# Attention with a gated channel mix: the last block's weights applied tile by tile, its last two tiles finished one by one, the first block's statistics in halves

**Profile.** How to read it: one execution, slowest core, us unless ns; L and a number is a source line. 1 busy time by engine, 2 the same in 40 slices (tenths; PEclk the granted TensorE clock), 3 DMA queues, 4 the chain that set the end, 5 groups by cost and what they waited for, 6 DMA issues and landing times.

```text
span 367.5 us, 6730 instructions
## 1 busy us (share of the span) xinstructions
PE 355.4 (97%) x2463; PEld 324.5 (88%) x2463; DVE 255.5 (70%) x561; ACT 238.9 (65%) x454; POOL 208.8 (57%) x238
## 2 busy tenths in 40 slices
PE   8999999999999999999999899999999999999985
PEld 6787888998999888799997789999999999999964
DVE  3679799597666886668169777768748588584455
ACT  2344536975697467696655763875657787788663
POOL 3011350767659454597745383626746599599951
PEclk9999999999999999999999999999999999999999
DMA  8600000000020003002000000200000000000001
GB/s 238 191 2 1 2 0 3 0 3 1 30 86 2 1 2 114 3 4 89 24 3 0 2 0 30 87 0 3 2 29 23 8 3 2 29 30 0 30 29 59
DMA packets 11938, 10.66 MB, mean 29 GB/s; under 512 B 1921, under 2 KB 11906, under 8 KB 11906
## 3 DMA queue, kind: packets, MB, share of 16 engines
q1 hardware_dynamic: 10544, 10.23, 8.8%
q10 hardware_dynamic: 1362, 0.01, 0.2%
HBM read 6.04 MB, written 4.19 MB: 28 GB/s over the span
## 4 chain that ended last, share of the span: by engine, by line
PE 79%; DVE 10%; POOL 5%; ACT 3%; issue 2%; ACTq 0%; DVEq 0%
PE W L725 16%; PE W L728 15%; PE W L729 15%; PE O L883 8%; PE O L885 8%; PE O L884 8%; PE W L759 3%; POOL mix_lo L331 2%; DVE mix L643 2%; DVE peak L600 1%; DVE x_in L621 1%; DVE stats L623 1%; PE O L908 1%; PE B L855 1%; PE B L864 1%
## 5 line engine op out<-in xcount | busy, mean ns | idle before, releaser
L325 POOL TENSOR_TENSOR p_lo<-st,p_hi 128x512 fp32r<-128x512 f32 (+1 forms) x79 | 90.7, 1166 | 49.1 <-ACT p_hi L372 48.6
L883 PE MATMUL O<-v_hi,p_hi 128*128 128x258 f32 x272 | 78.1, 287 | 0.0
L885 PE MATMUL O<-v_hi,p_lo 128*128 128x258 f32 x272 | 76.8, 282 | 0.0
L884 PE MATMUL O<-v_lo,p_hi 128*128 128x256 f32 x272 | 76.5, 281 | 0.0
L600 DVE TENSOR_TENSOR peak<-peak,W 128x512 f32<-128x512 f32 (+3 forms) x70 | 42.2, 602 | 43.1 <-ACT st L372 42.4
L372 ACT ACTIVATE st<-W 128x512 f32<-128x512 f32 (+1 forms) x79 | 42.0, 538 | 43.8 <-PE W L729 43.4
L728 PE MATMUL W<-xT_lo,kT_hi 128*128 128x512 f32 (+2 forms) x188 | 65.8, 350 | 0.0
L725 PE MATMUL W<-xT_hi,kT_hi 128*128 128x512 f32 (+2 forms) x188 | 64.7, 344 | 1.0 <-DVE v_lo L512 0.8
L729 PE MATMUL W<-xT_hi,kT_lo 128*128 128x512 f32 (+2 forms) x188 | 63.3, 336 | 0.0
L372 ACT ACTIVATE p_hi<-st 128x512 fp32r<-128x512 f32 (+1 forms) x79 | 45.5, 576 | 12.9 <-PE O L885 10.7
L408 ACT ACTIVATE st<-st 128x512 f32<-128x512 f32 (+1 forms) x79 | 44.9, 568 | 12.1 <-DVE st L612 12.0
(11 more groups left out here) (133 smaller groups left out, 771.6 us busy)
## 6 DMA issues: line engine op xcount, KB each, us to landing
out_dram<-gate SPq DMA_DIRECT2D x15, 256.0 KB, 2.2
x_in<-in_L_attn_y_all_dram SPq DMA_DIRECT2D x7, 512.0 KB, 4.1
x_in<-in_L_attn_y_all_dram SPq DMA_DIRECT2D x4, 128.0 KB, 3.7
h_row<-in_L_attn_Wk_dram SPq DMA_DIRECT2D x1, 256.0 KB, 3.3
h_row<-in_L_attn_Wq_dram SPq DMA_DIRECT2D x1, 256.0 KB, 3.7
st<-in_L_attn_Wv_dram SPq DMA_DIRECT2D x1, 256.0 KB, 3.9
st<-in_L_attn_Wo_dram SPq DMA_DIRECT2D x1, 256.0 KB, 4.4
mix<-in_L_ffn_W_k_dram SPq DMA_DIRECT2D x1, 256.0 KB, 5.6
```

Source lines behind the costliest of these rows:

```text
L325: g.tensor_tensor(p_lo[:, u % NP, r], score_tile(u), p_hi[:, u % NP, r].bitcast(f32), ALU.subtract)\
L883: mm(o[:, 0:VW], p_hi[:, u % NP, w], v_hi[:, j + b, :], start=j + b == 0, stop=False)
L884: mm(o[:, 0:C], p_hi[:, u % NP, w], v_lo[:, j + b, :], start=False, stop=False)
L885: last = mm(o[:, 0:VW], p_lo[:, u % NP, w], v_hi[:, j + b, :], start=False, stop=end)
```

**Timings so far.**

| what | value |
| --- | --- |
| median time of three executions | 369.13 us |
| the profiled execution's own time | 369.37 us |
| its span in the trace | 367.5 us |
| TensorE busy | 355.4 us (97%) |
| VectorE, ScalarE, GpSimd busy | 255.5, 238.9, 208.8 us |
| granted clock of TensorE, mean of the span | 0.999 |
| TensorE busy from 27 to 300 us | 269.32 of 273 us |
| TensorE busy from 350 to 360, from 360 to 367.5 us | 8.10, 3.68 us |
| last tile's gate and sum (VectorE) end at | 365.34 us |

**Reference program.**

```
x = x + softmax(mask((LN(x) Wq + bq)(LN(x) Wk + bk)^T / 16)) (LN(x) Wv + bv) Wo + bo
h = LN(x);  h_prev = h one row later (zeros first)
r = sigmoid((mu_r h + (1 - mu_r) h_prev) W_r^T)
k = (mu_k h + (1 - mu_k) h_prev) W_k^T
x = x + r * (square(relu(k)) W_v^T)
```

**Change tried.** The last block's second group keeps its two query tiles in one group for the scores, but its products with the values are listed tile by tile: all eight steps for query tile 2, then all eight for query tile 3. Its weights no longer use the three `p_hi` and `p_lo` buffers: they go into the storage of the keys, `kT_lo` and `kT_hi`, once all scores are done. The last part of the channel mix becomes two parts of one tile each. Their `kk` product still takes a window of 256 columns; the scaled copies for r follow behind those for k; the square is written by ScalarE as the high part and, again, by VectorE as the whole value, and the sum with x stands behind each tile's gate. In the first block, loads, statistics, powers (the reciprocal roots) and normalisation go by halves of two tiles, the first product with the folded weights takes its input half by half, and fewer idle matmuls stand before it (1 for 4). All tables of slots are new, and the filler matmuls of the end (`WARM`) go from 4 and 3 to 0 and 1. The diff, cut to its core:

```diff
-    PARTS = [(G, 0, TG) for G in range(NG - 1)] + [(NG - 1, 0, TG // 2), (NG - 1, TG // 2, TG // 2)]
+    PARTS = [(G, 0, TG) for G in range(NG - 1)] + [(NG - 1, 0, TG // 2), (NG - 1, 2, 1), (NG - 1, 3, 1)]
...
-    def pair(K, i):
-        return (PARTS[K][0] * TG + PARTS[K][1]) // 2 + i
+    UNITS = [max(1, n // 2) for G, t0, n in PARTS]
+    SINGLE = [K for K, (G, t0, n) in enumerate(PARTS) if n == 1]
+    def unit(K, i):
+        return sum(UNITS[:K]) + i
+    def unit_tiles(K, i):
+        G, t0, n = PARTS[K]
+        return range(t0 + 2 * i, t0 + min(2 * i + 2, n))
...
+    WARM = (0, 1)
+    PV_AT = [5, 8, 10, 12, 21, 21, 22, 22, 22, 23, 23, 24, 26, 26, 26, 27, 28, 28, 28, 29, 29, 29, 30, 30, 41, 41, 41, 42, 42, 42, 42, 42, 42, 43, 43, 43, 44, 44, 46, 48, 50, 53, 55, 55, 57, 58, 58, 60, 60, 60, 62, 62, 68, 68, 69, 70, 71, 71, 72, 72, 72, 75, 75, 75, 90, 105, 106, 142, 151, 157, 157, 157, 157, 157, 157, 157, 157, 157, 157, 157, 179, 207, 208, 208, 208, 224, 225]
...
+    HT_AT = [(19, 22), (27, 28), (33, 35), (51, 52), (58, 58), (69, 69), (112, 115), (193, 197), (197, 207), (248, 268)]
+    MIX_AT = [(22, 22), (28, 28), (35, 38), (52, 52), (58, 58), (69, 72), (136, 136), (199, 205), (213, 226), (287, 352)]
+    KK_AT = [(24, 24), (30, 30), (40, 40), (54, 54), (61, 61), (72, 72), (155, 155), (212, 220), (232, 243), (394, 503)]
+    RR_AT = [(24, 24), (31, 32), (40, 41), (54, 55), (61, 61), (90, 140), (155, 167), (226,), (340,), (509,)]
+    FF_AT = [(27, 27), (33, 33), (41, 42), (57, 57), (67, 68), (112, 137), (179, 205), (358,), (373,), (511,)]
+    END = 512
+    FT_AT = [(-2,), (3,), (3,)]
+    IDLE = (6, 1, 5, 6, 1)
...
+    def seen(u):
+        return [(b, q) for b in range(WIDE[STEPS[u][0]]) for q in tiles_of(u, b)]
+    PRODUCTS = [(u, seen(u)) for u in range(FIRST[NJ - 1])]
+    for q in range(GROUPS[NJ - 1][1], GROUPS[NJ - 1][1] + GROUPS[NJ - 1][2]):
+        PRODUCTS += [(u, [bq for bq in seen(u) if bq[1] == q]) for u in range(FIRST[NJ - 1], NS)]
+    LEAD = 2
...
+    def weights_slot(u):
+        if u >= FIRST[NJ - 1]:
+            return max(PV_AT[u] - LEAD, MB_AT[NJ - 1][0] + 1)
+        return max(PV_AT[u - NP] + 1 if u >= NP else 0, MB_AT[STEPS[u][0]][0] + 1)
+    P_AT = [weights_slot(u) for u in range(NS)]
...
+    def ended(w):
+        u, some = PRODUCTS[w]
+        return [q for b, q in some if diagonal(u, b) == q]
+    DONE_IN = {s: [(w, p) for w in PV_IN[s] for p in ended(w)] for s in SLOTS}
...
+        def weights(u):
+            if u < FIRST[NJ - 1]:
+                return p_hi[:, u % NP, :], p_lo[:, u % NP, :]
+            i = u - FIRST[NJ - 1]
+            n = T // GW
+            c = slice((i % n) * GW, (i % n + 1) * GW)
+            return kT_lo[:, i // n, c], kT_hi[:, i // n, c]
         @block.sync
         def _(sp):
@@ -262,8 +300,8 @@
...
-                sp.dma_start(x_in[:, 0, t, :], y_t[:, t, :]).then_inc(x0_loaded[t], 16)
+            for i in range(2):
+                sp.dma_start(x_in[:, 0, 2 * i:2 * i + 2, :], y_t[:, 2 * i:2 * i + 2, :]).then_inc(x0_loaded[i], 16)
             sp.dma_start(raw_v, halves(wv)).then_inc(wv_loaded, 16)
             sp.dma_start(raw_o, halves(wo)).then_inc(wo_loaded, 16)
...
             def act_low(J, h):
                 r = span(J)
                 pool.wait_ge(act_high, KC * J + h + 1)
-                g.tensor_tensor(act_lo[:, h, r], act[:, h, r], act_hi[:, h, r].bitcast(f32), ALU.subtract).then_inc(act_split, 1)
+                whole = act[:, h, r]
+                if J in SINGLE:
+                    pool.wait_ge(single_squared, KC * SINGLE.index(J) + h + 1)
+                    whole = single(J, h)
+                g.tensor_tensor(act_lo[:, h, r], whole, act_hi[:, h, r].bitcast(f32), ALU.subtract).then_inc(act_split, 1)
             def add_x1(J, i):
...
             def hT_part(J, h):
                 G, r = PARTS[J][0], span(J)
                 sc.wait_ge(hT_ready, KC * J + h + 1)
-                if J > 0 and h == 0:
+                if J > 0 and h == 0 and r.start == 0:
                     sc.wait_ge(prev_ready, G + 1)
                     sc.wait_ge(mix_split, 2 * KC * J)
                     sc.wait_ge(act_split, KC * J)
                 if J == 0:
                     sc.wait_ge(ffn_ready, 3)
-                bank = bank_of("hT", J, h)
-                a.activation(hT[:, h, r.start + 1:r.stop + 1], bank[:, r], ACT.Copy)
-                for j, mu in ((h, MU_K), (KC + h, MU_R)):
-                    last = a.activation(mix[:, j, r], bank[:, r], ACT.Copy, scale=cols[:, mu, h:h + 1])
-                last.then_inc(mu_done, 1)
+                def scaled(j, mu, h):
+                    return a.activation(mix[:, j, r], bank_of("hT", J, h)[:, r], ACT.Copy, scale=cols[:, mu, h:h + 1])
+                a.activation(hT[:, h, r.start + 1:r.stop + 1], bank_of("hT", J, h)[:, r], ACT.Copy)
+                if J in SINGLE:
+                    scaled(h, MU_K, h).then_inc(mu_done, 1)
+                    if h == KC - 1:
+                        for i in range(KC):
+                            scaled(KC + i, MU_R, i).then_inc(mu_r_done, 1)
+                else:
+                    scaled(h, MU_K, h)
+                    scaled(KC + h, MU_R, h).then_inc(mu_done, 1)
...
-                a.activation(act[:, h, r], act[:, h, r], ACT.Square).then_inc(squared, 1)
-                sc.wait_ge(squared, n)
-                sc.wait_ge(k_ready, KC * (J + 1))
-                high(act_hi[:, h, r], act[:, h, r], act_high)
+                if J in SINGLE:
+                    sc.wait_ge(k_ready, KC * (J + 1))
+                    a.activation(act_hi[:, h, r], act[:, h, r], ACT.Square).then_inc(act_high, 1)
...
+                    dve.wait_ge(x0_loaded[t // 2], 16)
                 elif t == 0:
                     dve.wait_ge(x_loaded[G % NX], 16 * (G // NX + (G % NX > 0)))
                 v.bn_stats(stats[:, t, :], x_in[:, G % NX, t, :]).then_inc(stat1, 1)
-                if t == TG - 1:
-                    dve.wait_ge(stat1, TG * (G + 1))
-                    for u in range(TG):
...
+                    for u in range(t - 1 if G == 0 else 0, t + 1):
                         last = v.bn_aggr(mean_var[:, u, :], stats[:, u, :])
                     last.then_inc(var1_ready, 1)
             def ln1_apply(G, t):
-                if t == 0:
-                    dve.wait_ge(rstd1_ready, G + 1)
-                    if G > 0:
-                        dve.wait_ge(xT_ready, KC * G)
+                if G == 0 and t % 2 == 0:
+                    dve.wait_ge(rstd1_ready, t // 2 + 1)
+                elif t == 0:
+                    dve.wait_ge(rstd1_ready, G + 2)
+                    dve.wait_ge(xT_ready, KC * G)
                 v.tensor_scalar(xhat[:, t, :], x_in[:, G % NX, t, :], mean_var[:, t, 0:1], rstd[:, t:t + 1],
                                 ALU.subtract, ALU.mult).then_inc(xhat_done, 1)
                 if t == TG - 1:
@@ -611,11 +674,12 @@
                     dve.wait_ge(mb_ready, J + 1)
                 v.tensor_tensor(score_tile(u), score_tile(u), bank_b[:, cols_of(u)], ALU.subtract).then_inc(sub_done, 1)
...
+                if J in SINGLE and j >= KC:
+                    dve.wait_ge(mu_r_done, KC * SINGLE.index(J) + h + 1)
+                else:
...
             def mix_low(J, j):
...
+                low(act_lo[:, h, r], single(J, h), act_hi[:, h, r], last_act_split)
+            def single_square(J, h):
+                r = span(J)
+                dve.wait_ge(k_relu, KC * J + h + 1)
+                dve.wait_ge(hT_ready, KC * SINGLE[0])
...
+                rows = gate[:, tiles.start:tiles.stop, :].rearrange("p t c -> p (t c)")
+                v.scalar_tensor_tensor(rows, rows, 1.0, bank_of("ff", J, i)[:, 0:len(tiles) * C], ALU.add, ALU.mult).then_inc(ff_used, 1)
+                if J in SINGLE:
+                    G, t = PARTS[J][0], tiles.start
+                    dve.wait_ge(ff_used, n)
+                    v.tensor_tensor(gate[:, t, :], gate[:, t, :], x_in[:, G % NX, t, :], ALU.add).then_inc(last_out_ready, 1)
...
+                    elif stage == "kk" and n in SINGLE:
+                        single_square(n, i)
+                        if n == LAST and i == KC - 1:
+                            for h in range(KC):
+                                act_low(n, h)
...
-            def by_rows(dst, i, x_hi, x_lo, w_hi, w_lo):
-                for t in range(2 * i, 2 * i + 2):
+            def by_rows(dst, tiles, x_hi, x_lo, w_hi, w_lo):
+                for i, t in enumerate(tiles):
                     rows = slice(t * P, (t + 1) * P)
-                    last = product(dst[:, (t % 2) * C:(t % 2 + 1) * C],
+                    last = product(dst[:, i * C:(i + 1) * C],
                                    [(x_hi[:, k, rows], x_lo[:, k, rows], w_hi[:, k, :], w_lo[:, k, :]) for k in range(KC)])
...
                     pe.wait_ge(ffn_split, 3)
-                pe.wait_ge(mix_split, 2 * KC * J + KC)
+                if J == LAST:
```

(169 more changed lines are left out.)

88 lines of the change are left out of this document (41 added, 47 removed).

**After the run.** Faster: a run takes 1.1% less time than it did.

The changed kernel takes 365.28 us (median of four executions, 365.0 to 365.4) against 369.19 us of the kernel before beside it (368.93 to 369.31). The ratio is 0.9894, with a 95% interval of 0.9877 to 0.9911, so it is 3.9 us faster. The time lies in the range that was stated; most of the gain came from another place than was said.

The account below looks back on a forecast made before the run. The prediction took TensorE, busy for 97% of the span, to bound the kernel. Savings of 1.9 us net at the end and 0.9 us at the start gave 366.3 us, range 363.8 to 369.4.

Parts of the forecast that it names:

- the new tables: Slot tables of the whole kernel: they may move the time by 1 us either way.
- put the middle aside: From 27 to 300 us TensorE is busy for 269.32 of 273 us, so only the two ends count.
- The start: First block: power and normalisation overlap by halves, saving 0.9 us, passed on because TensorE is full afterwards.
- The end: Last tiles: 4.6 us less chain, against about 1.7 us of work moved ahead and about 1 us inside; net 1.9 us.
- The chain behind the last product: From VectorE's taking up the last products to the span's end: 4.6 us less, against about 1 us of added work.
- To the start of the power: In the last chain, the second tile's statistics drop out, so the power starts about 1.3 us sooner.
- from `kk` to `ff`: In the last chain, without one of three ScalarE passes per half, 3.95 us should become 2.7.
- from `ff` to the end: At the end of the last chain, the second tile's gate and sum go, about 0.9 us.
- From the power to `kk`: In the last chain, scaled copies for k alone, on half the columns, should save about 1.2 us.
- The 1 us charged for the tile before's work inside the chain: ScalarE and VectorE do the tile before's work inside the last tile's chain, costing about 1 us.
- The work moved ahead of the last product: `kk` of the pair before and a few products of the tile before move ahead, costing about 1.7 us.
- The danger that was named: Tile 2's burst of eight products outruns GpSimd's splits: TensorE loses about 4 us, time 370.3 us; chance of slower 0.15.

**Why the time was right and its reason only in part.**

**The main cause is the new order in the middle of the kernel.** Counted from start to start of its matmuls (each distance less the usual one for that width), TensorE lost 6.49 us between the first score matmul and 300 us before the change and 3.55 us after it: 2.94 of the 4.23 us by which the span fell. In the kernel before, it waited from 200 to 207 us three times for one of its three banks (behind the splits of values and the scaled copies of the channel mix); after the change no wait is listed from 180 to 240 us. There 3.90 us were gained, of which a new wait for VectorE's maxima near 78 us took back about 1.1. The changed kernel with the old slots of the middle took 368.87 instead of 365.28 us, and the kernel before with only the new slots took 367.65 instead of 369.43 us. The prediction allowed the new tables 1 us either way and no gain. The step of the prediction that failed was to put the middle aside because TensorE was busy for 269.32 of 273 us there. A matmul's record is longer than the step to the next one (0.28 against 0.12 us), so a gap loses more than it shows as idle, and up to 6.49 us were there to be had. So the time was near by luck in part: the statement had 1.9 us from the end and none from the middle, and the middle's 2.94 us stood in for an end that by the traces gave nothing.

**The start was predicted at 0.9 us and gave 1.2.** The first score matmul moved from 19.08 to 17.88 us, and with the start undone the changed kernel took 366.41 us, 1.13 us more, so it was passed on as was said. But the statement gave it all to the halves of the power and the normalisation. With four idle matmuls put back and the halves kept, the time was 365.83 us: the three idle matmuls are about 0.55 us of the gain, and halves the other 0.58 us (366.41 - 365.83); in the traces they move the first score matmul by 0.79 and 0.49 us.

**The end was predicted at 1.9 us net, and by the traces it nets nothing**: the chain behind the last product, from VectorE's taking it up to the end of the span, fell by 3.35 us, TensorE's work ahead of it rose by 1.66 us, and its lost time from 300 us on by 1.61 us, which leaves -0.08 us. By itself it made the kernel slower: with the old start and the old slots of the middle it took 369.7 against 369.22 us. Its terms, one by one:

- The chain behind the last product was to fall by 4.6 less 1 us; it fell by 3.35. To the start of the power 1.24 us (predicted 1.3), from `kk` to `ff` 0.90 us (1.25), from `ff` to the end 0.82 us (0.9), all near.
- From the power to `kk` 1.2 us were expected and 0.39 came. The split that `kk` needs ended at 354.81 us, but TensorE, in its order, still had products of the tiles before, and `kk` started at 356.12. The 1 us charged for the tile before's work inside the chain was there, but on TensorE more than on ScalarE and VectorE, which were named.
- The work moved ahead of the last product was 1.66 us (predicted 1.7): 12 products at 0.12 us and two transposes at 0.109.
- What the sum left out, and the step of it that failed, are new waits between 300 us and the last product: 1.84 us lost against 0.23. The largest is near 340 us, where a transpose for tile 2's channel mix waits 0.72 us for a bank behind VectorE's gate of the block before.

Behind the new slots of the middle the new end does better: the kernel with both but the old start took 0.9922 of the time before, that with the slots, the old start and the old end 0.9951, a difference of about 1.1 us. Most of it is that the old end then loses 1.41 us from 300 us on instead of 0.23. So the end's worth hangs on the slots around it, from 0.5 us slower to 1.1 us faster.

**The danger that was named did not come.** The prediction feared that GpSimd would split too slowly for the burst of tile 2's eight products, at a loss of 4 us. The products do stand in one burst from 329.84 us on, and GpSimd splits at 1.26 us a step (10.10 us for eight), but it began at 324.59 us, and from 300 us on no wait of TensorE for these splits is listed: the work put ahead of the burst covers them.

What stays open is which of the new slots do it. With the new slots of the second batch alone (blocks 4 to 6), all else as before, the kernel took 370.58 us: that cut made a new wait of 2.9 us, and its mean granted clock was lower in ten of twelve executions. It shows that these slots make no gain beside the old ones of the first batch, not how the gain is shared.

**What to carry to other kernels.**

Before a nearly full engine is put aside, count its loss from start to start of its instructions: here 97% busy hid 6.5 us, and the largest gain came from there. A change that shortens the last chain has to be charged with the work that it moves ahead of the last product and with the waits that this work makes there; here the two ate 3.3 us of 3.35. And a table of slots is one piece: half of a new one, joined with half of the old, made waits of 1 to 3 us at the seam.

**What the runs showed of the hardware.**

In the kernel with the new slots from block 4 on alone, TensorE waited 2.9 us near 154 us. After that its granted clock was 0.92 from 154 to 158 us and 0.83 from 158 to 166 us, between its two levels of 1.2 and 2.4 GHz as the mean of a stretch that has both; its matmuls of 256 columns started 0.21 us apart from 157.6 to 159.3 us, against 0.12 at the full level. From 166 us on it was 1.00 again. In the kernel before, whose waits in that part are 0.8 us or shorter, the mean from 27 to 350 us is 1.00. GpSimd's power took 1.05 us for 128x4 numbers, 0.73 us for 128x2 and 0.57 us for 128x1, so two halves together (1.45 us) cost more than the whole, and pay only since they overlap with VectorE.
